# Moving the first rounds of a 16-wide attention into the feed-forward layer ahead of it

### What does this kernel compute?

```python
def _L2_ffn_ref(x, ln_gamma, ln_beta, fc1_q, fc1_scales, fc1_bias, fc2_q, fc2_scales, fc2_bias):
    residual = x
    mu = jnp.mean(x, axis=-1, keepdims=True)
    var = jnp.mean(jnp.square(x - mu), axis=-1, keepdims=True)
    h = (x - mu) * jax.lax.rsqrt(var + EPS) * ln_gamma + ln_beta
    hf = h.reshape(-1, H)
    w1 = _dequant(fc1_q, fc1_scales, G)
    y = hf @ w1 + fc1_bias
    y = jax.nn.silu(y)
    w2 = _dequant(fc2_q, fc2_scales, G)
    z = y @ w2 + fc2_bias
    return residual + 0.5 * z.reshape(residual.shape)

def _L3_xattn_ref(query, key, value, in_proj_weight, in_proj_bias, out_proj_weight, out_proj_bias):
    scale = 1.0 / np.sqrt(D)
    wq, wk, wv = jnp.split(in_proj_weight, 3, axis=0)
    bq, bk, bv = jnp.split(in_proj_bias, 3, axis=0)
    q = jnp.einsum('bse,fe->bsf', query, wq) + bq
    k = jnp.einsum('bse,fe->bsf', key, wk) + bk
    v = jnp.einsum('bse,fe->bsf', value, wv) + bv
    ...
    scores = jnp.einsum('bhqd,bhkd->bhqk', q, k) * scale
    attn = jax.nn.softmax(scores, axis=-1)
    out = jnp.einsum('bhqk,bhkd->bhqd', attn, v)
    ...

x = x + _L2_ffn_ref(_layernorm(x, axis=-1), ...)
x = x + _L3_xattn_ref(_layernorm(x, axis=-1), ctx_1024, ctx_1024, ...)
x = x + _L3_ffn_ref(_layernorm(x, axis=-1), L3_ffn_weight, L3_ffn_bias)
```

### What does the change do?

The function `narrow_front` is new. It holds the work of the attention up to its first score: weights split in high and low parts, context of batch 0, k and q of batch 0, hT of batches 0 and 1, and the placing of units 0 and 1. The feed-forward layer calls its pieces between its own steps, and also makes the norms of batches 2 to 5 into a buffer `rest`. The attention then starts at step 0, with v of batch 0 in it and q and k of batch 1 a little elsewhere. The two loops of the layer over its groups are written out. Buffers move: the attention's operands lie in the weight areas, the quantiser's work space in buffers of its own stage, and the last layer's weights at another offset. The same arithmetic is done.

```diff
@@ -705,6 +705,8 @@
 
     STATS, APPLY, CTX = -14, -13, -9
     FIRST = STATS
+    if ready:
+        FIRST = 0
     EVENTS = []
     for f in range(B):
         EVENTS += [(8 * f - 10, 0, "hT", f), (8 * f - 8, 0, "q", f), (8 * f - 6 if f != 0 else -12, 0, "k", f),
@@ -712,6 +714,15 @@
     for u in range(NUNIT):
         EVENTS += [(4 * u + 4, 2, "mT", u), (4 * u + LAG + 6, 2, "OT", u), (4 * u + LAG + 8, 2, "BT", u)]
 
+
+    if ready:
+        done = [("hT", 0), ("q", 0), ("k", 0), ("hT", 1)]
+        sooner = {("v", 0): (0, 1), ("q", 1): (1, 0), ("k", 1): (3, 0)}
+        EVENTS = [(*sooner.get((kind, n), (s, o)), kind, n) for s, o, kind, n in EVENTS if (kind, n) not in done]
+
+    def context_step(f):
+
+        return FIRST if f == 0 else 1 if ready and f == 1 else 8 * f + CTX
 
     BLOCK, TOP, TINY = 32, 7.5, 1e-30
     NBLK = TB * D // BLOCK
...
-        nb = norm_buffers(nc, ctx, stage, TB)
-        hn = sb("hn", [P, TB, D])
-        hT_hi, hT_lo = sb("hT_hi", [P, KC, S], F32R), sb("hT_lo", [P, KC, S], F32R)
-        ctxT = sb("ctxT", [P, KC, S])
-        ctx_hi, ctx_lo = sb("ctx_hi", [P, KC, S], F32R), sb("ctx_lo", [P, KC, S], F32R)
-        W_hi = [sb(f"W{kind}_hi", [P, KC, E], F32R) for kind in "qkv"]
...
@@ -829,19 +846,20 @@
                 place("q", u)
                 place("k", u)
 
-            context(0)
-            for name, dst, src in start:
-                sp.dma_start(dst, src).then_inc(sem[name], 16)
-            sp.wait_ge(sem["row_of_ones"], 1)
-            for i in range(2):
-                sp.dma_start(ka[i * HALF + K1:i * HALF + K2, :, :, :].rearrange("r g p s -> r (g p) s").bitcast(F32),
-                             row_of_ones[:, :].bitcast(F32).unsqueeze(1).to_broadcast([K2 - K1, RING * PPU, S])).then_inc(sem["ka_ones"], 16)
-            context(1)
-            place("k", 0)
-            place("k", 1, parts=(0,))
-            place("q", 0, parts=(1,))
-            place("k", 1, parts=(1, 2))
-            place("q", 1)
+            if not ready:
+                context(0)
+                for name, dst, src in start:
+                    sp.dma_start(dst, src).then_inc(sem[name], 16)
+                sp.wait_ge(sem["row_of_ones"], 1)
+                for i in range(2):
+                    sp.dma_start(ka[i * HALF + K1:i * HALF + K2, :, :, :].rearrange("r g p s -> r (g p) s").bitcast(F32),
+                                 row_of_ones[:, :].bitcast(F32).unsqueeze(1).to_broadcast([K2 - K1, RING * PPU, S])).then_inc(sem["ka_ones"], 16)
+                context(1)
+                place("k", 0)
+                place("k", 1, parts=(0,))
+                place("q", 0, parts=(1,))
...
@@ -865,9 +883,10 @@
                     if n == 0 and start:
                         pe.wait_ge(sem["ident"], 16)
                     pe.wait_ge(sem["hn"], n + 1)
+                    h = ready.rest[:, n - 2, :, :] if ready and 2 <= n < 6 else hn
                     for j in range(TB):
                         for kc in range(KC):
-                            last = nc.tensor.transpose(ps[:, kc * S + j * P:kc * S + (j + 1) * P], hn[:, j, kc * P:(kc + 1) * P], chip.ident[:, :])
+                            last = nc.tensor.transpose(ps[:, kc * S + j * P:kc * S + (j + 1) * P], h[:, j, kc * P:(kc + 1) * P], chip.ident[:, :])
                 elif kind in "qkv":
                     if n == 0:
                         pe.wait_ge(sem["W_lo"], "kqv".index(kind) + 1)
@@ -1116,7 +1135,7 @@
                     for k in range(9):
                         if T == item_step(i, k):
                             quantise(i, k)
-                for f in range(B):
+                for f in range(6 if ready else 0, B):
                     if T == 8 * f + STATS:
                         if f == 0 and start:
                             dve.wait_ge(sem["x_first"], 16)
@@ -1137,9 +1156,9 @@
                     early_stats(nc, dve, chip, e_sem, g)
                 if norms_ahead(T, 1) is not None:
                     early_apply(nc, dve, chip, e_sem, norms_ahead(T, 1))
-                if T == STATS:
+                if T == STATS and not ready:
                     weights_low("k")
-                if T == APPLY:
+                if T == APPLY and not ready:
                     weights_low("q")
                     weights_low("v")
 
...
@@ -1271,8 +1290,8 @@
                     read_round(*this)
                     if this == ("q", 0):
                         place_first_queries()
-                for f in range(B):
-                    if T == (8 * f + CTX if f != 0 else FIRST):
+                for f in range(1 if ready else 0, B):
+                    if T == context_step(f):
                         context_high(f)
                 if 0 <= t < NT:
                     exponentials(t, 1)
...
@@ -1346,9 +1366,9 @@
 
             for T in range(FIRST, LAST + 1):
                 for f in range(B):
-                    if T == 8 * f + STATS:
+                    if T == 8 * f + STATS and not (ready and f < 6):
                         norm_rstd(nc, pool, chip, sem, nb, TB, f)
-                    if T == (8 * f + CTX if f != 0 else FIRST):
+                    if T == context_step(f) and not (ready and f == 0):
                         context_low(f)
...
@@ -2130,10 +2150,152 @@
     return q
 
 
-def quantised_ffn(nc, chip, stage, w, prefetch, q):
+def narrow_front(nc, chip, stage, w, even, even_parts, odd_parts):
+
+
+    p = Bufs()
+    E, NCH, RING, PPU, HD, HALF = D, D // P, 4, 4, 16, 64
+    K1, K2 = 3 * HD, 3 * HD + 2
+    SCALE = HD ** -0.5
+    at = 2624
+    places = {}
+    for name in ("hn", "ctxT", "hT_hi", "hT_lo", "ctx_hi", "ctx_lo", "Wq_hi", "Wk_hi", "Wv_hi", "k_hi", "k_lo", "q_hi", "q_lo"):
+        area = even if name in ("hn", "ctxT") else even_parts
+        places[name] = area[:, at:at + 512].rearrange("p (k s) -> p k s", k=2)
+        at += 512
+    p.hn, p.ctxT, p.hT_hi, p.hT_lo, p.ctx_hi, p.ctx_lo = (places[n] for n in ("hn", "ctxT", "hT_hi", "hT_lo", "ctx_hi", "ctx_lo"))
+    p.W_hi = [places[f"W{kind}_hi"] for kind in "qkv"]
+    p.k_hi, p.k_lo, p.q_hi, p.q_lo = (places[n] for n in ("k_hi", "k_lo", "q_hi", "q_lo"))
+    p.row_of_ones = even_parts[0:K2 - K1, at:at + S]
+    at += S
+    p.nb = Bufs()
+    p.nb.stats = even[:, at:at + 6 * TB].rearrange("p (j s) -> p j s", j=TB)
+    p.nb.mv = even[:, at + 12:at + 12 + 2 * TB].rearrange("p (j s) -> p j s", j=TB)
+    p.nb.veps, p.nb.rstd = even[:, at + 16:at + 16 + TB], even[:, at + 18:at + 18 + TB]
+    p.qa, p.ka = (odd_parts[:, i * 4096:(i + 1) * 4096].rearrange("p (r g s) -> p r g s", r=RING, g=PPU) for i in range(2))
+    p.rest = nc.alloc_sbuf_tensor_at(f"{stage}_rest", [P, 4, TB, D], F32, offset=-(-chip.stage_base // 32) * 32)
+    sem = {name: nc.alloc_semaphore(name=f"{stage}_{name}")
+           for name in ("stats aggr veps rstd hn hTp hT_hi hT_lo bq W_hi W_lo ctx ctx_hi ctx_lo row_of_ones ka_ones "
+                        "kp k_hi k_lo qp q_hi q_lo qrow0 qrow1 qrow2 qrow3 krow0 krow1 krow2 krow3").split()}
+    p.sem = sem
+    weights = {"q": (w.WqT, p.W_hi[0], w.Wq_lo), "k": (w.WkT, p.W_hi[1], w.Wk_lo), "v": (w.WvT, p.W_hi[2], w.Wv_lo)}
+
+    def context(sp, f):
+        after(sp, sem["ctx_lo"], f)
+        for kc in range(KC):
+            sp.dma_start(p.ctxT[:, kc, :], chip.ctxT_dram[kc * P:(kc + 1) * P, f * S:(f + 1) * S]).then_inc(sem["ctx"], 16)
+
+    def ones(sp):
+        sp.wait_ge(sem["row_of_ones"], 1)
+        for i in range(2):
+            sp.dma_start(p.ka[i * HALF + K1:i * HALF + K2, :, :, :].rearrange("r g p s -> r (g p) s").bitcast(F32),
+                         p.row_of_ones.bitcast(F32).unsqueeze(1).to_broadcast([K2 - K1, RING * PPU, S])).then_inc(sem["ka_ones"], 16)
+
+    def place(sp, kind, u):
+        hi, lo, to = (p.q_hi, p.q_lo, p.qa) if kind == "q" else (p.k_hi, p.k_lo, p.ka)
+        sp.wait_ge(sem[kind + "_lo"], 1)
+        for t, piece in enumerate((hi, lo, hi) if kind == "q" else (hi, hi, lo)):
+            for i in range(2):
+                row = i * HALF + t * HD
+                sp.dma_start(to[row:row + HD, u, :, :].bitcast(F32),
+                             piece[i * HALF:(i + 1) * HALF, u, :].bitcast(F32)).then_inc(sem[f"{kind}row{u}"], 16)
+
+    def transpose_h(pe, f, ps):
+        after(pe, sem["hT_lo"], f)
+        pe.wait_ge(sem["hn"], f + 1)
+        for j in range(TB):
+            for kc in range(KC):
+                last = nc.tensor.transpose(ps[:, kc * S + j * P:kc * S + (j + 1) * P], p.hn[:, j, kc * P:(kc + 1) * P], chip.ident[:, :])
+        last.then_inc(sem["hTp"], 1)
+
+    def project(pe, kind, ps):
+        if kind == "q":
+            pe.wait_ge(sem["k_lo"], 1)
+            pe.wait_ge(sem["hT_lo"], 1)
+        else:
+            pe.wait_ge(sem["ctx_lo"], 1)
+        pe.wait_ge(sem["W_lo"], "kqv".index(kind) + 1)
+        _, hi, lo = weights[kind]
+        h_hi, h_lo = (p.hT_hi, p.hT_lo) if kind == "q" else (p.ctx_hi, p.ctx_lo)
+        for o in range(2):
```

(197 more changed lines are left out.)

9 lines of the change are left out of this document (added).

### Where does the old version spend its time?

One profiled execution on the slowest core, in us unless ns is written; L12 is line 12 of the kernel. 1 busy time (PEld: TensorE's weight loads), 2 busy tenths in 40 slices (PEclk: granted clock), 3 DMA queues, 4 the chain that ended last, 5 costly groups with the idle time before them and its releaser, 6 DMA issues. The chain is left out here.

```text
span 1658.2 us, 29352 instructions
## 1 busy us (share of the span) xinstructions
PE 1421.3 (86%) x9650; PEld 1144.0 (69%) x9650; DVE 1082.6 (65%) x2481; ACT 841.9 (51%) x1960; POOL 478.8 (29%) x426
## 2 busy tenths in 40 slices
PE   4899883999999769999999985799777995888885
PEld 3666553888888668888888863699655884655553
DVE  4677645666665648777778777544387735687776
ACT  2466552444444447666667664255345442554551
POOL 2112002667777610000000000455323302144343
PEclk7899886999999979999999997799988996798997
DMA  5322134555566355554555433122262003221210
GB/s 146 123 88 83 53 103 165 132 161 139 130 153 151 59 149 134 134 120 114 121 127 119 107 112 135 45 77 78 87 218 83 1 0 82 73 76 61 66 47 26
DMA packets 140109, 168.91 MB, mean 102 GB/s; under 512 B 20136, under 2 KB 131880, under 8 KB 137448
## 3 DMA queue, kind: packets, MB, share of 16 engines
q1 hardware_dynamic: 114712, 131.16, 27.4%
q0 software_dynamic: 16032, 27.01, 7.6%
q10 hardware_dynamic: 9264, 9.44, 1.9%
HBM read 75.66 MB, written 24.12 MB: 60 GB/s over the span
## 5 line engine op out<-in xcount | busy, mean ns | idle before, releaser
L1226 ACT ACTIVATE a_probT<-a_t 128x512 f32<-128x512 f32 x256 | 151.8, 601 | 172.4 <-PE a_t L946 144.8
L1027 DVE TENSOR_REDUCE a_nmax<-a_s 128x2 f32<-128x512 f32 x256 | 171.0, 685 | 101.4 <-PE a_s L942 101.2
L942 PE MATMUL a_s<-a_ka,a_qa 48*128 48x256 f32 x512 | 124.9, 346 | 46.8 <-DVE a_nmax L1027 21.7
L63 POOL TENSOR_TENSOR a_rstd<-a_veps,minus_half 128x2 f32<-128x2 f32 x32 | 23.2, 724 | 480.3 <-DVE a_veps L57 480.2
L942 PEld LDWEIGHTS a_s<-a_ka,a_qa 48*128 48x128 f32 x512 | 79.8, 205 | 107.5 <-issue 59.7
L597 ACT ACTIVATE a_prob<-a_score,a_nmax 128x256 f32<-128x256 f32 x256 | 120.0, 479 | 34.4 <-DVE a_nmax L490 34.2
L490 DVE TENSOR_REDUCE a_nmax<-a_score 128x2 f32<-128x512 f32 x128 | 87.9, 687 | 75.7 <-PE a_score L383 75.7
L1762 POOL DMA_INDIRECT x_rows<-early_hn,scatter_row x60 | 129.5, 2159 | 16.4 <-issue 16.4
L946 PE MATMUL a_t<-a_qa,a_ka 50*128 50x256 f32 x512 | 124.9, 342 | 2.5 <-DMA a_qa<-a_m_lo 1.3
L1706 ACT ACTIVATE f_gate<-f_gate 128x512 f32<-128x512 f32 x64 | 38.3, 599 | 131.9 <-PE f_gate L1511 113.6
L1621 DVE TENSOR_TENSOR f_y<-f_gate,f_value 128x512 f32<-128x512 f32 x64 | 44.1, 688 | 81.8 <-PE f_value L1511 81.8
(11 more groups left out here) (382 smaller groups left out, 4418.4 us busy)
## 6 DMA issues: line engine op xcount, KB each, us to landing
area_odd<-in_L_experts SPq DMA_DIRECT2D x15, 1536.0 KB, 6.8
a_k_hi<-a_k_fresh_hi SPq DMA_DIRECT2D x128, 128.0 KB, 2.4
a_ctxT<-in_ctxT SPq DMA_DIRECT2D x64, 128.0 KB, 2.7
a_ka<-a_k_hi SPq DMA_DIRECT2D x128, 64.0 KB, 2.6
a_k_lo<-a_k_fresh_lo SPq DMA_DIRECT2D x64, 128.0 KB, 2.4
a_q<-a_q_fresh_lo SPq DMA_DIRECT2D x64, 128.0 KB, 2.4
a_q<-a_q_fresh_hi SPq DMA_DIRECT2D x62, 128.0 KB, 2.4
a_qa<-a_q_hi SPq DMA_DIRECT2D x120, 64.0 KB, 2.6
```

Of the source, the lines that this page charges most:

```text
L942: last_s = nc.tensor.matmul(ps_s[i][:, half, :], qa[rows, u % RING, j, half * P:(half + 1) * P], ka[rows, u % RING, j, :], start=True, sto ...
L1027: nc.vector.tensor_reduce(nmax[:, u % 2, :, i * PPU + j], ps_s[i][:, :, :], AX.X, ALU.max, negate=True).then_inc(sem["nmax"], 1)
L1226: nc.scalar.activation(probT[:, t % NPT, i, :, :], ps_t[i][:, :, :], ACT.Exp).then_inc(sem["exp"], 1)
```

### What were the times without the change?

| | |
|---|---|
| median of 3 runs | 1656.29 us (1650.82 to 1656.81) |
| the profiled execution's own time | 1660.04 us |
| its span | 1658.2 us |
| busy: TensorE matmul, VectorE, ScalarE, GpSimd | 1421.3, 1082.6, 841.9, 478.8 us |
| mean granted TensorE clock | 0.915 of full speed |

### Did it help?

The edit saved 1.5% of the run time.

| | before | after |
|---|---|---|
| median | 1656.55 us (1650.82 to 1657.43, 4 runs) | 1633.49 us (1629.81 to 1638.31, 4 runs) |
| span of the profiled execution | 1658.2 us | 1629.5 us |
| ratio, 95% interval | | 0.9848 (0.9811 to 0.9885) |

The change makes the kernel faster by 23 us in the medians, 1.5% by the ratio. The two profiled executions lie 28.7 us apart; 4.2 us of that stand ahead of the sixth stage, in code that the change leaves alone (a ScalarE cast of the layer's weights, `f_W_hi<-f_W`, starts at 1257.32 before and at 1253.15 after, and at 1251.72 in another execution with the same code ahead of it), so they aren't the change's.

What follows compares the result with a forecast made beforehand. The prediction took the limit to pass between engines, with TensorE filled in the block-scaled layer and a chain through every engine between the stages. 19.5 + 5 + 4 - 8 = 20.5 us off gave 1636 us, range 1626 to 1648.

Steps and rivals of the forecast that it cites:

- The gap between the stages: Between the layer's last addition and the attention's first score: moving the 20.3 us chain into the layer removes 19.5 us.
- The cost in the layer: In the feed-forward layer: 4.5 us of added TensorE work and 3.5 us of stalls, 8 us lost in all.
- way to the other side: In the layer: every group stalls about 7 us, TensorE's clock falls too, ending near 1662 us; no chance of its own.
- The clock at the start of the attention: Early attention: starting from a busy TensorE keeps the clock up, 5 us gained after paying for the projection of v.
- The norms: Attention: norms of batches 2 to 5 leave VectorE, which isn't always last there, so 4 of 8 us are gained.

### Why was the prediction right in its total, and wrong in two of its terms?

**The main cause.** The kernel is 23 us faster because the 20.3 us in which the attention projected and placed its first q and k between two stages now overlap with the feed-forward layer (0.5 us are left), and because four norms, 8 us of VectorE's time, left the attention's first 32 steps, which became 8.0 us longer when they were put back. The layer pays 7 to 8 us, and no less with the norms put back into the attention (8.7 us), so it pays for the first rounds. With the norms back the gain fell from 1.54% to 0.89%: 13 to 15 us belong to the moved first rounds, net of what they cost the layer (the interval takes in 9 to 21), and about 11 us to the norms.

**The gap between the stages: right.** The prediction took out 19.5 us. The first score starts 0.5 us after the layer's last addition, for 20.3 us: 19.8 us.

**The cost in the layer: right.** The prediction had 8 us, 4.5 of them TensorE's added work and 3.5 stalls. The layer got 7.1 us longer in one trace and 8.0 in another; the added matmuls and transposes were busy for 4.5 us. VectorE got 14.1 us more of work there (65.9 to 80.0), where the prediction had some 18. The stalls come early. VectorE splits the attention's weights for 3.0 us before its own additions, which come 3.0 us later, 1.1 us of it because the first split meets a subtraction of 1.74 us that the change moved to GpSimd (1.78 us where the third takes 0.68), and ScalarE then waits 3.89 us for a buffer of y. TensorE stood behind it and its mean granted clock over that group fell from 1.00 to 0.94, and to 0.88 in the second trace: the forecast had this in its way to the other side only. In the last group the two added norms cost nothing (22.7 us in both kernels). VectorE meets GpSimd in another place too: an addition of 128x2 took 1.27 us beside a GpSimd addition of 2.70 us and ended as that one did, and 0.16 us later in the layer without it. The Trainium skill says on the page SBUF — State Buffer, section Who interferes with whom, that a VectorE instruction with two SBUF inputs contends with a GpSimd instruction that reads SBUF, for ports that are an exclusive lock, and that one with at most one SBUF input, outside the 2-port modes, doesn't. The trace agrees: the statistics, with one SBUF input, kept their 0.74 us beside the same GpSimd addition. The first split fits as well. This second meeting is no new cost of the change, as in the old kernel three low parts of y took 4.62 us beside these GpSimd additions, at 0.69 us each without them.

**The clock at the start of the attention: the term was 5 us, and the traces give 0 to 2.5.** The step that failed was to take the low clock (0.50, the 1.2 GHz level) of the first steps as a result of the idle TensorE ahead of them, and to price it by a projection that takes 2.86 us at 0.50 and 1.61 at full speed. With TensorE kept busy all through the gap of the old kernel, at a clock of 1.00, the attention took 264.0 us for 266.5, and the kernel 0.9983 of its time (0.9959 to 1.0006). With TensorE held idle for 20 us ahead of the new kernel's attention, that took 256.1 us for 256.2. And a kernel that went warm into the attention but kept the norms needed 266.4 us, all of the old time. The Trainium skill, page TensorE: Matmul & The Clock Gate, section Terms, puts the penalty of throttled time at that time times one less the clock's ratio; for the 12.2 us of low clock that the filling took out of the first 16 steps (32.7 to 20.5 us) that is an estimated 6.1 us. The trace has 2.3 us (50.46 to 48.12), and the measurement decides. TensorE's matmuls were busy for 3.6 us less in these steps (41.7 to 38.1), and part of that turned into waiting: over the first 32 steps the scores waited 12.1 us for VectorE's maxima, where they had waited 9.9. The 0 to 2.5 us rest on single traces; the interval of the filled kernel's time doesn't exclude the 5 us.

**The norms: too small, the term was 4 us and is 8 to 11 in the changed kernel.** The step that failed was that "VectorE isn't always last there", for which only 4 of the 8 us were counted. The first 32 steps of the attention, in microseconds, in all eight traces:

| kernel | steps | VectorE busy | left over |
|---|---|---|---|
| old | 102.6 | 75.9 | 26.7 |
| changed | 93.2 | 67.9 | 25.3 |
| changed, second trace | 93.7 | 68.0 | 25.7 |
| changed, norms put back | 101.7 | 76.3 | 25.4 |
| changed, made-up work in the norms' place | 102.9 | 75.6 | 27.3 |
| changed, TensorE idle for 20 us ahead | 96.5 | 68.0 | 28.5 |
| old, TensorE kept busy ahead | 100.6 | 75.9 | 24.8 |
| old, without the norms | 97.8 | 68.2 | 29.6 |

With the first rounds in the layer, 8.3 us of norms made the steps 8.0 us longer, and 7.6 us of made-up work 9.2 us. VectorE's 25 to 27 us of idle time took in neither. In the old kernel, with its first rounds in place, half was nearly right for these steps: 7.6 us less of VectorE's work gave 4.7 us, and only with later steps, whose instructions are the same, does the trace come to 8.1 us. So VectorE's work sets much of the length of this stretch, and not all: what is left over goes from 24.8 to 29.6 us. The waits of the old kernel over the first 102 us of the attention (microseconds in all, times, longest), VectorE's and then TensorE's:

```profile
DVE a_nmax L1027 <- PE a_s L942: 26.5, 15, 3.6
```

```profile
PE a_s L942 <- DVE a_nmax L1027: 9.1, 16, 1.3
```

VectorE idles for the next score, 26.5 us, and the scores wait in turn for the maxima, 9.1 us. Work put in front of a maximum makes that maximum late, and the score behind it, whose wait VectorE then has as before: that is the reading which fits the rows. TensorE's waits bear it out in part. In the first 32 steps of the changed kernel the scores waited 5.2 and 6.0 us for maxima, with the norms put back 9.9 us and with the made-up work 9.3 us. The rest of the 8.0 and 9.2 us isn't in these waits; TensorE's matmuls were also busy for longer, 82.8 and 85.5 us for 77.5 and 79.8. That it is VectorE's time which counts, and not what waits for the norms, is settled by the made-up work, which nobody waits for: with it the kernel took 0.9926 of the old one's time (0.989 to 0.9961), with the norms 0.9911 and with neither 0.9846.

**The two misses have opposite signs.** 5 and 4 us were forecast for the attention, 11.5 and 10.3 us were measured from its first maximum to the end in two traces, and the layer cost 7.1 and 8.0 us for 8. So the sum came out at 1636 for 1633.5 us, by luck in its middle: the total gives no support to how that was split.

**What stays open.** The norms cost 8 us in the first 32 steps; in the times they are worth 11, and 7 where the first rounds were left in place, and the intervals of these times reach about 5 us to either side. The norms alone gave 0.46% and the moved rounds alone 0.89%, both 1.54%; whether each is worth more beside the other, as the first 32 steps say (4.7 and 0.9 us alone, 8.9 to 9.3 together), is within these intervals. The change also writes out the layer's loops over its groups and moves buffers, and this was not tried apart from the moved rounds. Some 3 us of the norms' price stand behind the maximum of step 63, in a stretch whose instructions are the same in all these kernels: 55.9 us with the norms put back and 52.6 us without. Nearly all of it is one wait of VectorE for an output projection, 6.62 us and 3.71 without the norms, and the mean granted clock of the whole stretch is 0.74 and 0.82. Below are TensorE up to that projection and VectorE's wait for it in the kernel with the norms, then in the changed kernel:

```profile
1598.68 1.93 PE L981 MATMUL a_o<-a_probT,a_vb 128*32 128x256 f32 x16
...
1601.27 2.49 PE L936 MATMUL a_proj<-area_even,a_oT 128*128 128x256 f32 x8
...
1603.87 0.69 DVE L1053 TENSOR_TENSOR x_tok<-x_tok,a_proj 128x512 f32<-128x512 f32 x1 [6.62 <-PE a_proj L936]
```

```profile
1590.86 1.07 PE L981 MATMUL a_o<-a_probT,a_vb 128*32 128x256 f32 x16
...
1592.29 1.99 PE L936 MATMUL a_proj<-area_even,a_oT 128*128 128x256 f32 x8
...
1594.39 0.69 DVE L1053 TENSOR_TENSOR x_tok<-x_tok,a_proj 128x512 f32<-128x512 f32 x1 [3.71 <-PE a_proj L936]
```

The sixteen matmuls of the first line take 1.93 us in the one and 1.07 in the other: here a low clock does stand in front of a wait that ends late. Why it is low there with the norms was not tried.

### What carries over to other kernels?

When a short operation sits in an in-order engine inside a loop of two engines that wait for each other, don't discount it because the engine looks idle: here 8 us of norms on an engine that was busy for three quarters of the time cost 8 to 11 us in the changed kernel, and 5 to 8 in the old one. Look for a stage where the same engine waits for a long matmul phase instead; there the same norms cost nothing. A chain that a stage runs before its first useful matmul can move whole into the stage before it, and the price is what delays that stage's own hand-offs, above all work put in front of an addition or a buffer release. A low clock in the records isn't a price until it is shown to be one: keep the engine warm with dead work, or hold it idle, and see whether the time moves.

### What did the runs show of the hardware?

- TensorE that stood idle for 21.40 us, at a granted clock of 0.51, had 0.75 over the next 9 us, and the attention behind it took 256.1 us for 256.2.
- A TensorE that was kept at 1.00 up to the first score had 20.5 us of the low clock in the next 48.1 us all the same, so an idle TensorE ahead of a stage isn't all that brings it down. What does inside the stage was not tried.
- Norms put between the low parts of y, in a phase bound by matmuls, left the last group at 22.7 us, though VectorE's gap ahead of a low part shrank from 0.71 us to nothing in places.
- A VectorE addition of 128x2 with two SBUF inputs took 1.27 us beside a GpSimd addition and 0.16 us without; statistics with one input took 0.74 us either way.
